# Routing and expert products of three mixture-of-experts layers in one stage

## The diff under test

`route` and `run_experts` become one function with one block for layers 0, 2 and 3. TensorE computes the logits and goes on with gate and up products of units 0 to K-1 (K = 10, 12, 13), with the transposes of the gate weights between them; the down products start from unit K on, two for each new unit until they have caught up. ScalarE copies U of the first K + 4 units to SBUF. VectorE gates every second of the first K units itself. The logits and the turned gate weights use the banks of Y. Layer 2 holds 5 sets of expert weights instead of 3. Outside these three layers, `route` of layer 1 issues 17 instead of 24 clock-keeping products, and every `normalise` 3 instead of 6. The VectorE steps of the routing themselves (`largest`, `chosen`, the softmax and the capacity rule) are the ones of `route`.

```diff
-                keep_clock(nc, g, inv[2], 6, P)
+                keep_clock(nc, g, inv[2], 3, P)
...
-                keep_clock(nc, g, turn_idle, 24, P)
+                keep_clock(nc, g, turn_idle, 17, P)
...
-def run_experts(nc, g, name, x, gates, experts, hidden, W, gate_index, base=None, resident=None):
...
+    E, NH, NT = experts, hidden // P, N // P
     U = NBLK * NH
     TOTAL = E * U
-    HB, SB, LEAD, WB, GB = 4, 4, 2, 3, 4
+    FIRST, SECOND, K = early
+    COPIED = K + 4
+    SB, HB, LEAD, WB, GB = K + 2, 10, 2, W.buffers if W else 0, 3 if capacity is not None else 4
...
-        Y = [ph.ps(f"Y{i}", [P, BANK]) for i in range(NBLK)]
+        Y = ph.ps("Y", [P, NBLK, BANK])
...
+        def by_dve(n):
+            return n < K and n % 2 == 1
+        def pool_gated(n):
+            return n // 2 + 1 if n < K else (K + 1) // 2 + n - K + 1
         with nc.Block() as blk:
             @blk.sync
             def _(sp):
+                sp.wait_ge(s["gates_out"], 2)
+                sp.dma_start(gates_out, gT[:, :]).then_inc(s["gates_stored"], 16)
+                sp.wait_ge(s["gates_stored"], 16)
                 for e in range(E):
                     k = e % GB
                     if e >= GB:
-                        sp.wait_ge(s["gated"], U * (e - GB + 1))
-                    sp.dma_start(gate[:, k, :], gates[e:e + 1, :].partition_broadcast(P).rearrange("p o n -> p (o n)")).then_inc(gate_loaded[k], 16)
+                        sp.wait_ge(s["h_ready"], U * (e - GB + 1))
+                    sp.dma_start(gate[:, k, :], gates_out[e:e + 1, :].partition_broadcast(P).rearrange("p o n -> p (o n)")).then_inc(gate_loaded[k], 16)
...
-                    if n >= 2:
+                    if 2 <= n < COPIED + 2:
+                        pe.wait_ge(s["u_copied"], n - 1)
+                    elif n >= 2:
                         pe.wait_ge(s["h_ready"], n - 1)
...
-                for n in range(TOTAL + LEAD):
-                    if n < TOTAL:
-                        gate_up(n)
-                    if n >= LEAD:
-                        down(n - LEAD)
+                for t in range(NT):
+                    last = nc.tensor.matmul(logits[:, t * E:(t + 1) * E], x[:, t * P:(t + 1) * P], w, start=True, stop=True)
+                last.then_inc(s["scored"], 1)
+                for n in range(FIRST):
+                    gate_up(n)
+                if capacity is not None:
+                    pe.wait_ge(slots_ready, 1)
+                    nc.tensor.matmul(totals, g.ones[:, :], flat(slots), start=True, stop=True).then_inc(ranked, 1)
+                    nc.tensor.matmul(ranks, g.part("tri"), flat(slots), start=True, stop=True).then_inc(ranked, 1)
+                for n in range(FIRST, SECOND):
+                    gate_up(n)
+                pe.wait_ge(s["shifted"], 2)
+                for t in range(NT):
+                    last = nc.tensor.transpose(Y[0:E, t // 4, (t % 4) * P:(t % 4 + 1) * P], ex[:, t, :], g.ident[:, :])
+                    if t == 7:
+                        last.then_inc(s["turned"], 1)
+                last.then_inc(s["turned"], 1)
+                for n in range(SECOND, K):
+                    gate_up(n)
+                downs = 0
+                for n in range(K, TOTAL):
+                    gate_up(n)
+                    for _ in range(2):
+                        if downs <= n - LEAD:
+                            down(downs)
+                            downs += 1
+                for n in range(downs, TOTAL):
+                    down(n)
...
+                def copy_gates():
+                    act.wait_ge(s["turned"], 1)
+                    nc.scalar.activation(gT[:, 0:2 * BANK].rearrange("e (x n) -> e x n", n=BANK), Y[0:E, 0:2, :], ACT.Copy).then_inc(s["gates_out"], 1)
                 weights_high(0)
                 for b in range(NBLK):
                     nc.scalar.activation(xh[:, block(b)], x[:, block(b)], ACT.Copy).then_inc(s["x_high"], 1)
+                act.wait_ge(s["shifted"], 1)
+                nc.scalar.activation(ex[:, :, :], ex[:, :, :], ACT.Exp).then_inc(s["exp_done"], 1)
                 for n in range(TOTAL):
+                    if n == SECOND:
+                        copy_gates()
                     act.wait_ge(s["g_full"], n + 1)
                     if n >= SB:
                         act.wait_ge(s["h_ready"], n - SB + 1)
                     nc.scalar.activation(sg[:, n % SB, :], G[n % 2][:, 0:TB], ACT.Silu).then_inc(s["silu_done"], 1)
+                    if n < COPIED:
+                        act.wait_ge(s["u_full"], n + 1)
+                        nc.scalar.activation(uu[:, n, :], UP[n % 2][:, 0:TB], ACT.Copy).then_inc(s["u_copied"], 1)
...
+                split = 0
+                for e in range(1, (K + 1) // U + 1):
+                    weights_low(e)
+                    split = e
                 for n in range(TOTAL):
                     e, b = n // U, n % U // NH
-                    if n % U == 0:
-                        pool.wait_ge(gate_loaded[e % GB], 16 * (e // GB + 1))
-                    pool.wait_ge(s["silu_done"], n + 1)
-                    part = sg[:, n % SB, :]
-                    nc.gpsimd.tensor_tensor(part, part, gate[:, e % GB, block(b)], ALU.mult).then_inc(s["gated"], 1)
+                    if not by_dve(n):
+                        if n % U <= 1 and (n % U == 0 or by_dve(n - 1)):
+                            pool.wait_ge(gate_loaded[e % GB], 16 * (e // GB + 1))
+                        pool.wait_ge(s["silu_done"], n + 1)
+                        part = sg[:, n % SB, :]
+                        nc.gpsimd.tensor_tensor(part, part, gate[:, e % GB, block(b)], ALU.mult).then_inc(s["gated_pool"], 1)
...
+                    V.tensor_tensor(xl[:, block(b)], x[:, block(b)], xh[:, block(b)].bitcast(F32), ALU.subtract).then_inc(s["x_low"], 1)
+                dve.wait_ge(s["scored"], 1)
+                src = logits[:, 0:NT * E].rearrange("p (t e) -> p t e", e=E)
+                if bias is None:
+                    ordered(V.tensor_copy(L[:, :, :], src))
+                else:
+                    ordered(V.tensor_tensor(L[:, :, :], src, bias.unsqueeze(1).to_broadcast([P, NT, E]), ALU.add))
+                largest()
+                V.tensor_tensor(ex[:, :, :], L[:, :, :], wide(top[:, :, 0:1]), ALU.subtract).then_inc(s["shifted"], 1)
...
+                split = (K + 1) // U
                 for n in range(TOTAL):
-                    dve.wait_ge(s["gated"], n + 1)
-                    dve.wait_ge(s["u_full"], n + 1)
+                    e, b = n // U, n % U // NH
+                    value = sg[:, n % SB, :]
+                    if by_dve(n):
+                        if n % U <= 1:
+                            dve.wait_ge(gate_loaded[e % GB], 16 * (e // GB + 1))
+                        dve.wait_ge(s["silu_done"], n + 1)
+                        V.tensor_tensor(value, value, gate[:, e % GB, block(b)], ALU.mult).then_inc(s["gated_dve"], 1)
+                        dve.wait_ge(s["gated_dve"], n // 2 + 1)
+                    else:
+                        dve.wait_ge(s["gated_pool"], pool_gated(n))
+                    if n < COPIED:
+                        dve.wait_ge(s["u_copied"], n + 1)
+                        factor = uu[:, n, :]
+                    else:
+                        dve.wait_ge(s["u_full"], n + 1)
+                        factor = UP[n % 2][:, 0:TB]
                     if n >= HB:
                         dve.wait_ge(s["h_used"], n - HB + 1)
-                    nc.vector.tensor_tensor(h[:, n % HB, :], sg[:, n % SB, :], UP[n % 2][:, 0:TB], ALU.mult).then_inc(s["h_ready"], 1)
-                    if n % U == 0 and n // U + 1 < E:
+                    V.tensor_tensor(h[:, n % HB, :], value, factor, ALU.mult).then_inc(s["h_ready"], 1)
+                    if n % U == 0 and split < n // U + 1 < E:
...
-        route(nc, g, "f0r", g.HT, g.part("f0_w"), g.part("f0_b"), 8, 2, g.gates[0:8, :])
-        run_experts(nc, g, "f0", g.HT, g.gates, 8, 256, W, 4)
+        routed_experts(nc, g, "f0", g.HT, g.part("f0_w"), g.part("f0_b"), 8, 2, g.gates[0:8, :], 256, W, 4, (0, 4, 10))
-        W = ExpertWeights(ph, 32, P, 3, sources)
+        W = ExpertWeights(ph, 32, P, 5, sources)
+        routed_experts(nc, g, "f2", g.HT, g.part("f2_w"), g.part("f2_b"), 32, 4, g.gates[0:32, :], P, W, 6, (0, 7, 12), base=h0, carry=carry[:, :])
+        routed_experts(nc, g, "f3", g.HT, g.part("f3_w"), None, E, 2, g.gates[0:E, :], H, None, 7, (6, 9, 13), capacity=int(1.25 * N / E), resident=(lambda which, e, c: WT[:, e, which, c, :], lambda e: WT[:, e, 0:2, :, :].rearrange("p m c d -> p (m c d)")))
```

More of the change, by code:

```diff
@@ L1857, in first, with routed_experts @@
             self.load(sp, e)
-def run_experts(nc, g, name, x, gates, experts, hidden, W, gate_index, base=None, resident=None):
-    E, NH = experts, hidden // P
```

(142 more changed lines are left out.)

## The computation

```python
probs = jax.nn.softmax(xf @ gate_w.T, axis=-1)
top_p, top_i = jax.lax.top_k(probs, K)
w = top_p / (jnp.sum(top_p, axis=-1, keepdims=True) + 1e-09)
...
rank = jnp.cumsum(oh, axis=0) - 1
my_rank = jnp.sum(rank * oh, axis=-1)
keep = (my_rank < capacity).astype(w.dtype)
comb = jnp.einsum('tk,tke->te', w * keep, oh.astype(w.dtype))
for e in range(E):
    g = jax.nn.silu(xf @ gate_proj_w[e].T)
    u = xf @ up_proj_w[e].T
    out = out + comb[:, e:e + 1] * (g * u @ down_proj_w[e].T)
```

## The kernel as it stood

| | before |
|---|---|
| time, median of 3 runs | 2153.05 us (2147.88 to 2153.94) |
| the profiled execution's own time | 2152.76 us |
| its span in the profile | 2150.9 us |
| TensorE (PE) busy | 1986.0 us, 92% |
| VectorE (DVE), ScalarE (ACT), GpSimd (POOL) busy | 1127.9, 747.8, 939.7 us |
| mean granted clock of TensorE | 0.91 |

### Its profile

One profiled execution on the slowest core, in us unless ns is written; L12 is line 12 of the kernel. 1 busy time (PEld: TensorE's weight loads), 2 busy tenths in 40 slices (PEclk: granted clock), 3 DMA queues, 4 the chain that ended last, 5 costly groups with the idle time before them and its releaser, 6 DMA issues. The chain is left out here.

```text
span 2150.9 us, 31357 instructions
## 1 busy us (share of the span) xinstructions
PE 1986.0 (92%) x11698; PEld 1498.1 (70%) x11698; DVE 1127.9 (52%) x1945; ACT 747.8 (35%) x1521; POOL 939.7 (44%) x903
## 2 busy tenths in 40 slices
PE   5997998899789999889998999899998999999898
PEld 3676775888567777644548997577776666667676
DVE  2453332799348888667786553333333333333433
ACT  1443332688334444244003333133332322222232
POOL 0000661677116777332465442055654344443364
PEclk9998998999679999999996555899999999999899
DMA  7882211000100211000000000044442322211210
GB/s 309 331 337 91 76 32 41 1 0 0 32 36 32 64 45 52 18 2 1 33 0 1 0 0 0 20 173 146 141 139 94 123 86 87 87 58 60 87 52 18
DMA packets 49959, 156.17 MB, mean 73 GB/s; under 512 B 4423, under 2 KB 27060, under 8 KB 49188
## 3 DMA queue, kind: packets, MB, share of 16 engines
q1 hardware_dynamic: 49828, 154.43, 19.7%
HBM read 153.10 MB, written 1.32 MB: 72 GB/s over the span
## 5 line engine op out<-in xcount | busy, mean ns | idle before, releaser
L1962 POOL TENSOR_TENSOR f_sg<-f_sg,f_gate 128x448 f32<-128x448 f32 x256 | 300.7, 1175 | 385.0 <-ACT f_sg L1950 198.4
L1979 DVE TENSOR_TENSOR f_h<-f_sg,f_U 128x448 f32<-128x448 f32 x256 | 158.9, 621 | 325.4 <-POOL f_sg L1962 325.4
L1950 ACT ACTIVATE f_sg<-f_G 128x448 f32<-128x448 f32 x256 | 139.7, 546 | 341.7 <-PE f_G L1891 341.7
L2514 POOL TENSOR_SCALAR x_v<-x_v 125x512 f32<-125x512 f32 x96 | 139.8, 1484 | 144.0 <-DVE x_v L2661 144.0
L1889 PE MATMUL f_G<-f_xh,f_wh 128*128 128x448 f32 x256 | 181.2, 708 | 18.5 <-DVE f_xl L1973 18.5
L2106 ACT ACTIVATE f_sg<-f_zc,f1w_vec 128x448 f32<-128x448 f32 x128 | 85.7, 670 | 141.0 <-DVE f_zc L2121 140.5
L2661 DVE TENSOR_TENSOR x_v<-x_kv,x_bvb 125x512 f32<-125x512 f32 x96 | 66.4, 692 | 125.3 <-PE x_kv L2551 125.3
L2630 ACT ACTIVATE x_kT<-x_kv,pack 128x500 f32<-128x500 f32 x96 | 65.0, 677 | 162.1 <-PE x_kv L2540 160.4
L2073 PE MATMUL f_Y<-f_h,f1w_raw 128*128 128x448 f32 x256 | 117.3, 541 | 0.1
L1925 PE MATMUL f_Y<-f_h,f2h_raw 128*128 128x448 f32 x256 | 116.7, 538 | 0.4 <-DVE f_h L1979 0.4
L2121 DVE TENSOR_SCALAR f_zc<-f_G,f_low,f_high 128x448 f32<-128x448 f32 x128 | 94.6, 739 | 37.5 <-PE f_G L2028 35.8
(11 more groups left out here) (447 smaller groups left out, 4639.7 us busy)
## 6 DMA issues: line engine op xcount, KB each, us to landing
f_gate<-gates SPq DMA_DIRECT2D x56, 896.0 KB, 5.1
x_ctxT<-in_ctxT_dram SPq DMA_DIRECT2D x32, 1500.0 KB, 10.7
x_ctx<-in_ctx_rows_dram SPq DMA_DIRECT2D x16, 1536.0 KB, 10.4
f1w_raw<-in_L_ffn_W_dram SPq DMA_DIRECT2D x16, 256.0 KB, 3.0
f2h_raw<-in_L_ffn_W_up_dram SPq DMA_DIRECT2D x64, 64.0 KB, 1.9
f0w_raw<-in_L_ffn_W_dram SPq DMA_DIRECT2D x24, 128.0 KB, 2.2
f3w_WT<-in_f_weights_dram SPq DMA_DIRECT2D x2, 1536.0 KB, 8.1
x1f_cT<-in_cT_x1f_dram SPq DMA_DIRECT2D x1, 2048.0 KB, 7.8
```

Source lines behind the costliest of these rows:

```text
L1950: nc.scalar.activation(sg[:, n % SB, :], G[n % 2][:, 0:TB], ACT.Silu).then_inc(s["silu_done"], 1)
L1962: nc.gpsimd.tensor_tensor(part, part, gate[:, e % GB, block(b)], ALU.mult).then_inc(s["gated"], 1)
L1979: nc.vector.tensor_tensor(h[:, n % HB, :], sg[:, n % SB, :], UP[n % 2][:, 0:TB], ALU.mult).then_inc(s["h_ready"], 1)
L2514: nc.gpsimd.tensor_scalar(vm, vm, 0.0, None, ALU.max).then_inc(s["vals_ready"], 1)
```

## Timing with the edit

Run time went down by 0.8%.

The changed kernel takes 2138.35 us (median of 6 runs), the one before 2154.47 us (6 runs): ratio 0.992, 95% interval 0.9902 to 0.9938, so 13 to 21 us less. The forecast was 34 us less. One run in six, at 2170.11 us, was a disturbed one; the ratio leaves it out.

The account below looks back on a forecast made before the run. The prediction took no throughput as the bound: TensorE waits for a serial chain. 54.4 - 6 - 7 - 8 - 4 - 3 = 26 us, plus 8 us from fewer clock-keeping products, made 34 us, 2119 us; 8 times in 10 between 2102 and 2136.

Parts of the forecast that it names:

- The gap of 54.4 us between logits and first product is what can be won.: Layers 0, 2 and 3, end of logits to first expert product: 14.7, 18.1 and 21.6 us, the most that can come off.
- The transposes: Transposes in the gap of layers 0, 2 and 3: they stay, about 2 us a layer, 6 us in the sum.
- The gate weights come hardly earlier, and TensorE waits again, 2 to 3.5 us a layer (8 us in all).: Layers 0, 2 and 3: TensorE runs out of early units before the gate weights arrive, 8 us off the gain.
- The new waits cost about 4 us of slow clock, on top of the 7.8 us there was.: Behind the two new waits: the clock can halve again, 4 us charged, none of the earlier 7.8 us credited.
- The backlog costs 1 us a layer.: Backlog on VectorE and GpSimd in layers 0, 2 and 3: about 1 us a layer, 3 us in the sum.
- The first SiLU waits behind the exponential, 1.5 to 3 us.: First SiLU of layers 0, 2 and 3 waits behind the routing's exponential, 7 us in the sum.
- Fewer clock-keeping products give 8 us.: 7 fewer in layer 1 give 2 us; 3 fewer in eight normalisations give at most 7 us, 6 taken.
- The strongest way to the other side: TensorE at clock 0.50 through 35 early units, catching up and normalisations: 2161 us; chance of slower by over 0.3%: 0.02.

## Afterwards

### Why the prediction was wrong: right direction, half the size

The main cause of the measured outcome: the change let TensorE's work fill the 54.4 us of gap in three layers but did not bring the gate weights forward, so TensorE ran out of early units and waited again, 20.9 us in all, and much of the work around these waits ran at half the clock. (The gap ran from the routing logits to the first expert product; early units are those whose gate and up products now run in it.) In layers 0, 2 and 3 the multiplication by the gate rows began 20.6, 24.3 and 27.5 us behind the first logits product before the change, and 19.6, 24.4 and 29.0 us behind it after. In the profile the three layers became 10.5 us shorter (583.2 to 572.7), with 30.9 us of idle time where there had been 33.0. With the gate rows of the first experts read at the start of the block from another array (which leaves out their routing weights) and the low part of the next expert's weights moved from VectorE to GpSimd, behind its early units, the same layers took 549.3 us and the whole kernel 2116.66 us in place of 2138.35.

- *The gap of 54.4 us between logits and first product is what can be won.* Right as a bound: products now follow the logits at once. It held 21.3 us of products that nobody reads. The transposes, charged with 6 us, kept TensorE busy for 5.1.
- *The gate weights come hardly earlier, and TensorE waits again, 2 to 3.5 us a layer (8 us in all).* Right in kind, but this step failed in size. The changed kernel waited 2.0, 3.3 and 4.4 us for its first gated product (a unit's product multiplied by its gate row), again 1 to 2 us for the second, and later for weights and one more product: 3.9, 8.4 and 8.6 us in layers 0, 2 and 3. That is 20.9 us, where these waits and the backlog (early units that lie ready when the gate rows land) were together charged with 11. With the gate rows there at once and nothing else changed, layers 0 and 3 took 6.8 and 9.6 us less, waits and slow clock together.
- *The new waits cost about 4 us of slow clock, on top of the 7.8 us there was.* This step failed too. The useful matmuls of the three layers took 12.9 us longer than before (PE busy less the dummy products: 528.9 to 541.8 us). Work lost 13.0 us to the clock in the stretches with the waits (granted clock 0.78 to 0.84, a mix of the 1.2 and 2.4 GHz levels), where the kernel before lost 8.4 behind its gaps. These 4.6 us more are nearly the forecast. Another 6.4 us were charged with nothing: they fell on logits and early units at the start of each layer, where products that nobody reads had taken the slow clock before. With the gate rows there at once and the low part on GpSimd behind its early units, idle time fell by 12.2 us and busy time by 11.3 us: on the whole a microsecond of wait cost nearly a second one. But not each: in that kernel waits of 1.0 to 1.8 us stayed in layer 2, and the clock behind them was 1.00. The Trainium skill, "TensorE: Matmul & The Clock Gate", Part 1, says that "the default state is throttled, and activity releases the throttle"; the trace agrees (the granted clock was 0.50 from 1393 to 1398 us, behind layer 2's first wait, and a product of 0.71 us took 1.25 there).
- *The backlog costs 1 us a layer.* Its rate was wrong, 1.5 us a VectorE operation and not 0.62. What that is worth stays open between nothing and some 6 us: with VectorE gating all the early units itself the kernel took 2135.57 us, the same within the noise, though the three layers were 5.7 us shorter in its trace. What was not seen is order: in layer 2 (four units to an expert) the low part of expert 4's weights stands behind 13 backlogged units on VectorE, and TensorE waited 4.1 us for it, 1.9 us in layer 3. Moving it to GpSimd shortened the two layers by 4.2 and 2.3 us. With this wait, 4.3 us of waits for gated products and the slow clock, layer 2 won 1.7 us of its gap of 18.1.
- *The first SiLU waits behind the exponential, 1.5 to 3 us.* Too much: TensorE waited 1.4 us for it in layer 2, and 0.2 or less in the others.
- *Fewer clock-keeping products give 8 us.* Mis-sized: done alone in the kernel before they gave 0.2% (0.4 to 7 us), of which 2.3 in layer 0, outside this term. What the sum put at nothing is that the broadcast products behind them in the normalisations ran slower: 51.2 us of TensorE in place of 42.9. (The traces have ten normalisations, not the eight of the forecast.) The trace of the changed kernel shows 8.1 us less outside the three layers (1567.7 to 1559.6), but between runs whose code is the same there that figure went from 1558 to 1568; how much of it is the change stays open.
- *The strongest way to the other side* (slow clock through all early units) came in small part: the clock was 0.50 for the first two early units of layer 0 (188 to 190 us) and 1.00 for the others (192 to 204 us).

So the two steps that failed are the size of the new waits (20.9 us for 11) and of the slow clock (11.0 us more than before, for 4). With the sizes measured here the sum for the three layers gives 54.4 - 5.1 - 1.6 - 20.9 - 11.0 = 15.8 us, where 10.5 were measured; about 5 us stay unassigned.

### What to carry to other kernels

Work pulled ahead of a result helps only until it runs out: compare (units that can run ahead) x (their time) with the arrival of the late operand, and start that operand's path first. Charge new TensorE waits of some microseconds about twice in all, and ask which work takes the slow clock once the dummy products are gone. And look at what stands behind a backlog on each in-order engine: preparation of the next tile belongs ahead of it, or on an engine that has none, but not ahead of the work that the backlog waits for.

### What the runs showed of the hardware

Copying U from PSUM to SBUF made a VectorE operation sensitive to GpSimd: with both operands in SBUF and GpSimd busy it took 1.53 to 1.55 us, with GpSimd idle 0.62. With U read from PSUM it took 0.61 us beside a busy GpSimd as well; such a pair is rare, and this one stands at 1413.6 us in the trace of the changed kernel with only the low part moved to GpSimd. GpSimd slowed too, 11.05 us for 8 operations (1.38 each) in place of 1.14. Which of the two pays changes: in the kernel in which VectorE multiplied all early units by the gate rows itself, one product of two SBUF operands took 0.63 us, and the GpSimd operation beside it 1.59 (at 1406.9 us). The Trainium skill, "GPSIMD Engine Reference", section 1 (Specifications), says that GpSimd's SBUF interfaces are shared with VectorE, with contention for VectorE instructions with two SBUF inputs; the trace agrees.
